# A fused FFN, attention and FFN block on eight cores: no repeated projections, the first part's orders changed, the bias additions of the tail moved

## The chip, the cores and the metric

The kernel runs on the eight cores of one Trainium2 chip. Each core has its own TensorE (PE), VectorE (DVE), ScalarE (ACT), GpSimd (Pool) and SyncE (SP, which only issues transfers here). Each core computes two of the sixteen sequences, with no traffic between cores. The metric is the device time of the slowest core in microseconds (us).

## What is computed

The reference, cut to what matters (x is 16 x 512 x 128, 16 heads of size 8, the hidden layer of the FFN has 512 units):

```python
x = L0_attn_x
x = x + 0.5 * ffn(layernorm(x), W1, b1, W2, b2)     # weights rounded to -1, 0, 1; exact gelu
x = x + attn(layernorm(x), wq, bq, wk, bk, wv, bv, wo, bo)
x = x + 0.5 * ffn(layernorm(x), W1, b1, W2, b2)

def attn(x, ...):
    q, k, v = proj(wq, bq), proj(wk, bk), proj(wv, bv)
    scores = einsum('bhqd,bhkd->bhqk', q, k) / sqrt(16)
    out = einsum('bhqk,bhkd->bhqd', softmax(scores), v)
    return out @ wo.T + bo
```

## The kernel before

A core's two sequences are called A and B. The program is written by hand as one stream of instructions for each engine, ordered by semaphores. An engine takes its own stream strictly in the order written, so a wait at one instruction holds back all that stands behind it.

**Stages.** The first part does the first FFN of A and of B, the projections of A, and, between the first scores, the projections of B. The middle is the attention: 8 groups of 4 heads (4 groups for each sequence), each group of 2 pairs of heads, each pair of 4 units of 128 rows, 64 units in all. The tail is the output projection and the second FFN of A, and then those of B in two halves ("pieces").

**A unit, twice.** Scores are computed once to find each row's maximum and once more, transposed, with the maximum already subtracted. `score(k)` is the first: two matmuls (L925) into one of two double banks; VectorE takes the row maxima with one reduction (`reduce_scores`, L675), which frees the bank. `shifted(u, s)` is the second (L948), one half s at a time into a ring of three banks; ScalarE turns it into probabilities (`exponential`, L490). `weighted` (L967) multiplies the probabilities by the values. TensorE runs `score` 9 units ahead of `shifted` (`LEAD`): `shifted_and_score(u, k)` issues `shifted(u, 0)`, `score(k)`, `shifted(u, 1)`.

**The way of a maximum.** After the fourth reduction of a pair v, Pool splits the maxima in two terms (`split_max`, L366 and L368); VectorE turns them with a transpose (`flip_max`, L682), which in the running loop stands one reduction later; SP and Pool each issue two transfers (`load_max` on SP, `send_max` on Pool, both L234), which lay the maxima beside the query rows. `shifted` of the pair's first unit waits for all four (`wait_max`). Pair 0 is needed at score 9, pair 1 at score 13, pair 2 at score 17.

**Rows.** The matmul operands of a group (`q_rows`, `k_rows`) are filled by SP's transfers from `q_parts` and `k_parts`, which hold a high and a low term of the projections (`parts_high` on ScalarE, `low_of_whole` on Pool, L342). Before that Pool clears them (`clear_rows`, L328). For the first group they are made on the spot from rows projected for it: ScalarE's `high_rows` (L453), then VectorE's `rows_out` (L631). EARLY is the first 128 columns of a tile, LATE the other 384, HALF the two halves.

**TensorE's first part**, at the places that matter: EARLY of the query rows, both halves of the key rows, LATE of the query rows, the query projection of A, a wait for the first FFN of B, the key projection of A, score 0. Between the scores stand the other projections (`project`, L873; `project_v`, L887). The bank `shared` holds B's value projection until ScalarE copies it (`whole_out(B, 2)`, L465); `weighted` then uses the bank. `hold_clock` repeats half of B's key projection into `shared`, a result that nobody reads.

**Pool's first part** is a long list: the inverse standard deviations (`inverse_std`, L317), clears, low terms, `add_to_v` (L336, the bias of the values), and the splits and sends in between.

**The tail of B** goes in two pieces: statistics, `inverse_std` on Pool (L418), `centred_piece` on VectorE (L787), transposes on TensorE (`turn_piece`, L1022), a high copy on ScalarE (`high_piece`, L558), a low term on VectorE (`low_piece`, L794), the hidden layer (`hidden_piece`, L1031 and L1032), the gelu, the output (L1039), the residual (L801). Pool adds the output bias to `res` for each piece (L422), once the piece has been normalised; the residual waits for that.

Of the kernel before, what the change touches and what calls it, by code (L numbers as in the profile page):

```python
# [24 lines left out]
CENTRED = 4  # L25
# [8 lines left out]
def build(nc, x, w1, w2, consts, out):  # L34
# [20 lines left out]
    with ExitStack() as ctx:  # L55
# [241 lines left out]
        def _(e):  # L297
# [77 lines left out]

            clear_v(A, 1)
            clear_rows(B, k_rows, slice(NG, NG + 1))
            inverse_std(A, att)
            ones_of_v(A)
            clear_rows(A, q_rows, slice(1, NG))  # L380
            inverse_std(B, att)
            low_of_whole(A, 0, q_parts, att[A].q_lo)
            e.wait_ge(q_rows_full, 1)
            e.tensor_tensor(q_rows[:, 0, 1, :], q_rows_whole[:, :], rows_high[:, 1, 1, :], ALU.subtract).then_inc(q_first[1], 1)
            low_of_whole(A, 1, k_parts, att[A].k_lo)
            clear_rows(B, k_rows, slice(NG + 1, NG + 2))
            split_max(0)
            clear_rows(B, q_rows, slice(NG, NG + 1))
            clear_rows(B, q_rows, slice(NG + 1, NG + 2))
            send_max(0)  # L390
            split_max(1)
            low_of_whole(B, 0, q_parts, att[B].q_lo)
            send_max(1)
            clear_rows(B, k_rows, slice(NG + 2, NG + 3))
            add_to_v(A)
            split_max(2)
            clear_rows(B, k_rows, slice(GROUPS - 1, GROUPS))
            send_max(2)
            low_of_whole(B, 1, k_parts, att[B].k_lo)
# [20 lines left out]
            for i in range(2):  # L420
                e.wait_ge(last.steps[i], CENTRED + T // 2)
# [4 lines left out]
        def _(e):  # L426
# [80 lines left out]
            high_rows(0, 0, HALF[0], k_rows_ps, 1, s_pair[1][:, 0, :], is_low_k, bk_low, k_rows_high)  # L507
            e.wait_ge(const_in, 16)
            high_rows(1, 0, EARLY, q_rows_ps, 1, st_bank[2], is_low_q, bq_low, q_rows_high)
            high_rows(0, 0, HALF[1], k_rows_ps, 2, s_pair[1][:, 1, :], is_low_k, bk_low, k_rows_high)  # L510
# [16 lines left out]
            whole_out(B, 2, shared)  # L527
# [5 lines left out]
            exponential(5, 2, 1)  # L533
            exponential(6, 3, 0)
# [49 lines left out]
        def _(e):  # L584
# [148 lines left out]
            reduce_scores(12)  # L733
            flip_max(2)
            reduce_scores(13)
# [92 lines left out]
        def _(e):  # L828
# [51 lines left out]

            def hold_clock():
                e.wait_ge(whole_done[B], 3)
                project_columns(B, wk_s, shared, HALF[0])
# [183 lines left out]
            project_columns(A, wk_rows[0], s_pair[1][:, 1, :], HALF[1]).then_inc(k_rows_ps, 1)  # L1067
            project_columns(A, wq_rows[0], st_bank[0], LATE).then_inc(q_rows_ps, 1)
            project(A, wq_s, st_bank[1], att[A].q_ps)
            e.wait_ge(first[B].done, T)  # L1070
            project(A, wk_s, shared, att[A].k_ps)
            score(0)
            e.wait_ge(q_first[0], 2)
# [163 lines left out]
```

## Time and profile before

| | us |
|---|---|
| median of 3 runs (141.75 to 142.11) | 142.01 |
| the profiled execution | 142.69 |
| its span on the slowest core, core 0 | 140.9 |
| spans of the other cores | 139.1 to 139.9 |
| busy: PE, DVE, ACT, POOL | 132.2, 108.6, 105.0, 68.7 |
| the same from 27 to 45 us | 16.94, 17.39, 16.27, 15.10 of 18 |
| the same from 45 to 109 us | 63.12, 60.95, 54.87, 27.61 of 64 |
| the same from 109 to 141 us | 29.00, 15.91, 19.89, 6.75 of 32 |

Times in the rows are microseconds from the start of the span, on the slowest core. A row of a timeline gives start, busy time, engine, line, operation, tile written and read, shapes, and the number of instructions merged in it; in brackets it has the idle time of that engine just before and what ended it. Matmuls are pipelined, so the busy time of a group includes the drain of its last one, which lies beside the next group. PEld is TensorE's loading of weights.

### The profile page before, as it was taken

How to read it: one execution, taken by the hardware profiler on the slowest of the kernel's cores; microseconds unless marked ns; L12 is line 12 of the kernel's file. 1: busy time of each engine (PE TensorE's matmuls, PEld its weight loads, DVE VectorE, ACT ScalarE, POOL GpSimd, SP SyncE). 2: the span in 40 equal slices, each digit the busy share in tenths (PEclk: the TensorE clock that was granted, in tenths of full speed). 3: DMA queues.
4: the chain of work that ended last, by engine and by line, in shares of the span. 5: the costliest groups of instructions: out<-in, count | busy, mean ns of one | idle time of the engine just before them, and what ended most of it. 6: DMA issues, size and time to landing. Idle time of an engine off the chain costs nothing.

```text
span 140.9 us, 3039 instructions; the slowest of 8 cores (139.1 to 140.9 us)
## 1 busy us (share of the span) xinstructions
PE 132.2 (94%) x1048; PEld 74.3 (53%) x1048; DVE 108.6 (77%) x202; ACT 105.0 (75%) x206; POOL 68.7 (49%) x117
## 2 busy tenths in 40 slices
PE   4968999998998999999999999999999999999992
PEld 4966999664743334334334333433334445359891
DVE  0755364999999899899899899899899615668711
ACT  4039463988999988888889789789789599953660
POOL 7837995569799897176133133134134121502500
PEclk9999999999999999999999999999999999999999
DMA  4850000131122311322311212211000000000012
GB/s 126 201 178 0 5 0 0 33 94 40 39 64 57 78 40 41 59 61 62 76 44 36 75 34 53 75 40 44 0 2 5 5 2 0 0 2 5 0 74 74
DMA packets 5895, 6.42 MB, mean 46 GB/s; under 512 B 2584, under 2 KB 3320, under 8 KB 5880
## 3 DMA queue, kind: packets, MB, share of 16 engines
q1 hardware_dynamic: 4856, 6.16, 17.0%
q0 software_dynamic: 1024, 0.07, 0.6%
q8 instruction: 8, 0.13, 0.4%
q14 instruction: 7, 0.06, 0.1%
HBM read 1.78 MB, written 0.52 MB: 16 GB/s over the span
## 4 chain that ended last, share of the span: by engine, by line
PE 43%; DVE 32%; issue 9%; POOL 7%; DMA 5%; ACT 1%; SPq 1%; DVEq 0%; POOLq 0%
DVE row_max L675 29%; PE shared L967 8%; PE st_bank L867 5%; DMA h<-in_w 5%; PE st_bank L948 4%; PE s_pair L978 3%; PE st_bank L1039 3%; PE shared L867 3%; PE st_bank L873 2%; PE s_pair L925 2%; DVE m_turned L682 2%; PE s_pair L839 2%; POOL q_rows L234 1%; PE s_pair L845 1%; POOL k_rows L328 1%
## 5 line engine op out<-in xcount | busy, mean ns | idle before, releaser
L675 DVE TENSOR_REDUCE row_max<-s_pair 128x2 f32<-128x1024 f32 x64 | 76.2, 1215 | 3.4 <-PE s_pair L925 2.3
L490 ACT ACTIVATE probs<-st_bank 128x512 f32<-128x512 f32 x122 | 66.0, 601 | 11.2 <-PE st_bank L948 6.9
L948 PE MATMUL st_bank<-q_rows,k_rows 64*128 64x512 f32 x122 | 44.2, 446 | 0.4 <-DMA q_rows<-m_turned 0.4
L925 PE MATMUL s_pair<-k_rows,q_rows 64*128 64x512 f32 x128 | 43.4, 453 | 0.6 <-DVE k_rows L631 0.4
L967 PE MATMUL shared<-probs,v_aug 128*32 128x256 f32 (+1 forms) x456 | 39.0, 417 | 0.1
L948 PEld LDWEIGHTS st_bank<-q_rows,k_rows 64*128 64x128 f32 x122 | 18.2, 185 | 25.2 <-ACT probs L490 19.3
L234 POOL DMA_DIRECT2D q_rows<-m_turned x32 | 18.6, 582 | 14.5 <-DVE m_turned L682 14.2
L967 PEld LDWEIGHTS shared<-probs,v_aug 128*32 128x32 f32 x456 | 9.3, 108 | 19.0 <-ACT probs L490 13.5
L925 PEld LDWEIGHTS s_pair<-k_rows,q_rows 64*128 64x128 f32 x128 | 17.2, 184 | 3.3 <-DVE k_rows L631 1.1
L366 POOL CAST m_stage<-row_max 128x8 fp32r<-128x8 f32 x16 | 3.0, 190 | 25.0 <-DVE row_max L675 25.0
L434 ACT ACTIVATE h<-s_pair,const 128x512 f32<-128x512 f32 x12 | 7.7, 689 | 5.6 <-PE s_pair L845 3.1
L317 POOL TENSOR_TENSOR rstd<-var_eps,minus_half 128x4 f32<-128x4 f32 x5 | 5.1, 1030 | 9.3 <-DVE var_eps L598 9.3
L895 PE MATMUL shared<-ones 128*128 128x128 f32 x32 | 6.6, 394 | 2.0 <-POOL ident L313 2.0
L867 PE MATMUL st_bank<-w_t,h 128*128 128x128 f32 x64 | 7.8, 275 | 0.0
L867 PEld LDWEIGHTS st_bank<-w_t,h 128*128 128x128 f32 x64 | 7.6, 192 | 0.1
L588 DVE BATCH_NORM_STATS2 stats<-res 128x6 f32<-128x128 f32 x20 | 4.3, 280 | 4.3 <-DMA res<-in_x 4.2
L895 PEld LDWEIGHTS shared<-ones 128*128 128x128 f32 x32 | 6.3, 302 | 2.0 <-POOL ident L313 2.0
L873 PE MATMUL st_bank<-x_t,const 128*128 128x256 f32 (+2 forms) x24 | 6.6, 397 | 0.1
L328 POOL MEMSET k_rows<- 128x1024 f32 (+1 forms) x5 | 6.5, 1300 | 0.0
L328 POOL MEMSET q_rows<- 128x1024 f32 (+2 forms) x4 | 6.3, 1602 | 0.0
L477 ACT ACTIVATE h<-h 128x512 f32<-128x512 f32 x2 | 1.3, 629 | 6.2 <-DMA h<-in_w 6.2
L978 PE MATMUL s_pair<-ident,o_sb 128*128 128x128 f32 x28 | 4.6, 285 | 0.9 <-DVE row_max L675 0.2
(140 smaller groups left out, 170.1 us busy)
## 6 DMA issues: line engine op xcount, KB each, us to landing
q_rows<-q_parts SPq DMA_DIRECT2D x28, 64.0 KB, 2.0
k_rows<-k_parts SPq DMA_DIRECT2D x28, 64.0 KB, 2.0
const<-in_consts SPq DMA_DIRECT2D x1, 640.0 KB, 7.7
res<-in_x SPq DMA_DIRECT2D x2, 256.0 KB, 3.4
h<-in_w SPq DMA_DIRECT2D x2, 256.0 KB, 6.8
q_rows<-m_turned SPq DMA_DIRECT2D x32, 2.0 KB
q_rows<-m_turned POOLq DMA_DIRECT2D x32, 2.0 KB, 1.7
out<-res SPq DMA_DIRECT2D x1, 256.0 KB, 2.0
```

The source lines that it names most:

```text
L234: e.dma_start(to[:, :, n, :], m_turned[n * BLOCK:n * BLOCK + 2 * PARTS * T, v % 2, :]).then_inc(landed, 16)
L328: i = e.memset(rows[:, groups, :, :].bitcast(F32), 0.0)
L434: e.activation(h[:, b, f, :], h_bank(f), ACT.Gelu, bias=b1_c[:, f:f + 1]).then_inc(ffn[b].h_ready, 1)
L490: e.activation(probs[:, v % PROB_SLOTS, kt, s, :], ring_bank(n)[:, :], ACT.Exp, scale=SCALE)\
L675: e.tensor_reduce(row_max[:, v % 2, :, t], score_bank(n)[:, :, :], AX.X, ALU.max).then_inc(s_used, 1)
L867: i = e.matmul(places[j], h[:, b, f, j * P:(j + 1) * P], w2_t[:, f, :], start=(f == 0 and j in starts), stop=(f == FT - 1), skip_group_che ...
L873: return e.matmul(bank[:, cols], weight, x_t[:, b, cols], start=True, stop=True)
L895: e.matmul(shared[:, 0:P], ones[:, :], ones[:, :], start=True, stop=True)
L925: i = e.matmul(score_bank(n)[:, s, :], q_rows[rows, g, hh, t * P:(t + 1) * P], k_rows[rows, g, hh, :], start=True, stop=True)
L948: e.matmul(ring_bank(n)[:, :], k_rows[rows, g, hh, kt * P:(kt + 1) * P], q_rows[rows, g, hh, :], start=True, stop=True).then_inc(bank_fill ...
L967: i = e.matmul(shared[VW * n:VW * n + VW, cols], v_aug[:, b, kt, GROUP * c + n, :], probs[:, slot, kt, s, cols], start=(kt == 0 and half = ...
L978: i = e.transpose(bank[:, j * P:(j + 1) * P], o_sb[:, j * P:(j + 1) * P], ident[:, :])
```

## The change

On TensorE the key projection of A, with its wait, moves ahead of LATE and of the query projection; score 3 moves ahead of A's value projection and score 8 ahead of the first half of B's. Both `hold_clock` calls go. The second half of B's value projection moves from behind score 8 to behind unit 11. ScalarE takes EARLY of the query rows ahead of the first half of the key rows, and copies B's value projection behind the sixth exponential instead of ahead of the first. VectorE's flip of pair 2 moves behind reduction 13. Pool's list is set anew between its first `inverse_std` of the attention and the split of pair 3; the instructions are the same, except that two clears which stood next to each other now stand apart. In the tail Pool's two additions both wait for both pieces.

```diff
@@ gpsimd
+            inverse_std(A, att)
             clear_v(A, 1)
+            clear_rows(A, q_rows, slice(1, NG))
+            ones_of_v(A)
+            inverse_std(B, att)
             clear_rows(B, k_rows, slice(NG, NG + 1))
-            inverse_std(A, att)
-            ones_of_v(A)
-            clear_rows(A, q_rows, slice(1, NG))
-            inverse_std(B, att)
             low_of_whole(A, 0, q_parts, att[A].q_lo)
+            low_of_whole(A, 1, k_parts, att[A].k_lo)
             e.wait_ge(q_rows_full, 1)
             e.tensor_tensor(q_rows[:, 0, 1, :], ...).then_inc(q_first[1], 1)
-            low_of_whole(A, 1, k_parts, att[A].k_lo)
+            clear_rows(B, q_rows, slice(NG, NG + 1))
             clear_rows(B, k_rows, slice(NG + 1, NG + 2))
             split_max(0)
-            clear_rows(B, q_rows, slice(NG, NG + 1))
-            clear_rows(B, q_rows, slice(NG + 1, NG + 2))
+            clear_rows(B, k_rows, slice(NG + 2, NG + 3))
             send_max(0)
             split_max(1)
+            clear_rows(B, q_rows, slice(NG + 1, NG + 2))
+            send_max(1)
             low_of_whole(B, 0, q_parts, att[B].q_lo)
-            send_max(1)
-            clear_rows(B, k_rows, slice(NG + 2, NG + 3))
             add_to_v(A)
+            low_of_whole(B, 1, k_parts, att[B].k_lo)
             split_max(2)
             clear_rows(B, k_rows, slice(GROUPS - 1, GROUPS))
             send_max(2)
-            low_of_whole(B, 1, k_parts, att[B].k_lo)
             clear_rows(B, q_rows, slice(NG + 2, GROUPS))
...
             for i in range(2):
-                e.wait_ge(last.steps[i], CENTRED + T // 2)
+                e.wait_ge(last.steps[0], CENTRED + T // 2)
+                e.wait_ge(last.steps[1], CENTRED + T // 2)
                 e.tensor_tensor(res[:, B, blocks(i), :], ...).then_inc(last.biased, 1)
@@ scalar
-            high_rows(0, 0, HALF[0], k_rows_ps, 1, ...)
             e.wait_ge(const_in, 16)
             high_rows(1, 0, EARLY, q_rows_ps, 1, ...)
+            high_rows(0, 0, HALF[0], k_rows_ps, 1, ...)
...
             whole_out(B, 1, st_bank[1])
-            whole_out(B, 2, shared)
             exponential(0, 0, 0)
...
             exponential(5, 2, 1)
+            whole_out(B, 2, shared)
             exponential(6, 3, 0)
@@ vector
             reduce_scores(12)
+            reduce_scores(13)
             flip_max(2)
-            reduce_scores(13)
@@ tensor
-            def hold_clock():
-                e.wait_ge(whole_done[B], 3)
-                project_columns(B, wk_s, shared, HALF[0])
...
             project_columns(A, wk_rows[0], s_pair[1][:, 1, :], HALF[1]).then_inc(k_rows_ps, 1)
+            e.wait_ge(first[B].done, T)
+            project(A, wk_s, shared, att[A].k_ps)
             project_columns(A, wq_rows[0], st_bank[0], LATE).then_inc(q_rows_ps, 1)
             project(A, wq_s, st_bank[1], att[A].q_ps)
-            e.wait_ge(first[B].done, T)
-            project(A, wk_s, shared, att[A].k_ps)
             score(0)
...
             project(A, wk_rows[1], st_bank[2], k_rows_ps)
+            score(3)
             e.wait_ge(whole_done[A], 1)
             project_v(A, st_bank[1])
-            score(3)
             score(4)
...
             project(B, wk_s, st_bank[1], att[B].k_ps)
+            score(8)
             project_v(B, shared, range(T // 2))
-            score(8)
-            project_v(B, shared, range(T // 2, T))
             shifted_and_score(0, 9)
             shifted_and_score(1, 10)
-            hold_clock()
             shifted_and_score(2, 11)
-            hold_clock()
+            project_v(B, shared, range(T // 2, T))
             shifted_and_score(3, 12)
```

## Rows read from the trace of the kernel before

**Rows 1.** Timeline of PE, units of the full stretch.
```profile
47.67 0.49 PE L948 MATMUL st_bank<-q_rows,k_rows 64*128 64x512 f32 x1
...
48.90 0.49 PE L948 MATMUL st_bank<-q_rows,k_rows 64*128 64x512 f32 x1
...
50.27 0.58 PE L925 MATMUL s_pair<-k_rows,q_rows 64*128 64x512 f32 x2
```
**Rows 2.** Timeline of PE, LATE with A's query projection, then A's key projection.
```profile
24.21 1.67 PE L873 MATMUL st_bank<-x_t,const 128*128 128x384 f32 x6
25.71 1.03 PE L873 MATMUL shared<-x_t,const 128*128 128x256 f32 x4
```
**Rows 3.** Timeline of ACT: LATE's high rows; B's value projection copied.
```profile
25.23 0.68 ACT L453 ACTIVATE rows_high<-st_bank,const 128x384 fp32r<-128x384 f32 x1
...
38.31 0.60 ACT L465 ACTIVATE h<-shared 128x512 f32<-128x512 f32 x1 [0.25 <-PE shared L887]
```
**Rows 4.** Timeline of DVE: B's first residual, LATE's rows, the second reduction.
```profile
23.42 0.69 DVE L625 SCALAR_TENSOR_TENSOR res<-shared,res 128x512 f32<-128x512 f32 x1 [1.79 <-PE shared L867]
...
26.46 0.61 DVE L631 SCALAR_TENSOR_TENSOR q_rows<-st_bank,const,rows_high 128x384 fp32r<-128x384 f32 x1
...
28.73 1.23 DVE L675 TENSOR_REDUCE row_max<-s_pair 128x2 f32<-128x1024 f32 x1 [0.29 <-PE s_pair L925]
```
**Rows 5.** Timeline of all engines: the first flip and the first shifted unit.
```profile
35.05 0.20 DVE L682 STREAM_TRANSPOSE m_turned<-m_stage 128x32 f32<-128x32 f32 x1
...
38.20 0.49 PE L948 MATMUL st_bank<-q_rows,k_rows 64*128 64x512 f32 x1
```
**Rows 6.** Timelines of PE and DVE: the second hold, score 12, reductions 10 to 12.
```profile
41.16 0.70 PE L873 MATMUL shared<-x_t,const 128*128 128x256 f32 x2
...
41.80 0.73 PE L925 MATMUL s_pair<-k_rows,q_rows 64*128 64x512 f32 x2
...
40.11 2.38 DVE L675 TENSOR_REDUCE row_max<-s_pair 128x2 f32<-128x1024 f32 x2
...
42.63 1.23 DVE L675 TENSOR_REDUCE row_max<-s_pair 128x2 f32<-128x1024 f32 x1
```
**Rows 7.** Timeline of POOL: the send of pair 1 to that of pair 2.
```profile
39.38 1.15 POOL L234 DMA_DIRECT2D q_rows<-m_turned  x2
...
41.44 1.29 POOL L336 TENSOR_TENSOR v_aug<-h,const 128x512 f32<-128x512 f32 x1
42.66 0.19 POOL L366 CAST m_stage<-row_max 128x8 fp32r<-128x8 f32 x1
...
43.07 0.95 POOL L328 MEMSET k_rows<- 128x1024 f32 x1
44.27 1.15 POOL L234 DMA_DIRECT2D q_rows<-m_turned  x2 [0.24 <-DVE m_turned L682]
```
**Rows 8.** Line 234 on POOL: landing of the pair issued at 39.38, then 49.41.
```profile
DMA to landing us min/median/max: 2.1/2.5/2.9
...
DMA to landing us min/median/max: 1.6/1.7/1.7
```
**Rows 9.** Timelines of DVE, POOL, ACT and PE: the two pieces of the tail.
```profile
129.94 0.61 DVE L787 SCALAR_TENSOR_TENSOR xn<-res,mean_var,rstd 128x128 f32<-128x128 f32 x2
130.88 1.07 DVE L787 SCALAR_TENSOR_TENSOR xn<-res,mean_var,rstd 128x128 f32<-128x128 f32 x2 [0.33 <-POOL rstd L418]
131.87 0.41 DVE L794 TENSOR_TENSOR x_lo<-shared,x_hi 128x256 fp32r<-128x256 f32 x1
...
130.81 0.72 POOL L422 TENSOR_TENSOR res<-res,b_half 128x256 f32<-128x256 f32 x1
...
131.17 0.38 ACT L558 ACTIVATE x_hi<-shared 128x256 fp32r<-128x256 f32 x1 [0.42 <-PE shared L1022]
...
132.38 0.36 PE L1031 MATMUL s_pair<-x_hi,w_t 128*128 128x256 f32 x1
```
**Rows 10.** Table of stretches: us, then PE, PEld, DVE, ACT, POOL busy, PEclk, DMA.
```profile
8.00:11.00 3.00, 1.49 (x12) 1.40 (x12) 1.50 (x6) 1.82 (x5) 0.21 (x1) 1.00 0.26 104
```

More of the change, by code:

```diff
@@ L506, in _ @@
             x_turned(A, st_bank[0:2], 2, range(1, 2))
-            high_rows(0, 0, HALF[0], k_rows_ps, 1, s_pair[1][:, 0, :], is_low_k, bk_low, k_rows_high)
             e.wait_ge(const_in, 16)
             high_rows(1, 0, EARLY, q_rows_ps, 1, st_bank[2], is_low_q, bq_low, q_rows_high)
+            high_rows(0, 0, HALF[0], k_rows_ps, 1, s_pair[1][:, 0, :], is_low_k, bk_low, k_rows_high)
             high_rows(0, 0, HALF[1], k_rows_ps, 2, s_pair[1][:, 1, :], is_low_k, bk_low, k_rows_high)
```

## The prediction

> **What bounds the kernel now.** I read the page's busy shares first, then the stretches of the middle and the start in order of time, then the last 14 us. From about 45 us on TensorE repeats one unit (two transposed score matmuls, one score matmul of 9 units later, half a weighted sum) every 1.23 us: the units' first matmuls stand at 47.67 and 48.90 [rows 1]. The third unit should bring its score at 50.13; it stands at 50.27, because the row maximum that frees its bank was late. These 0.14 us are TensorE's only stall there. A unit costs VectorE one reduction, and reductions follow each other in 1.15 (two in 2.38, one in 1.23 [rows 6]), so VectorE has slack in this stretch. So a delay of TensorE after 45 us reaches the end whole, and a delay of VectorE or Pool only if it makes TensorE wait. Before 45 us it is a chain of hand-overs: VectorE's reductions, the transfers of the maxima, and the first units. The tail is a chain through all engines, one pass per half sequence.
>
> **First part, TensorE order.** The key projection kA (four matmuls) moves ahead of LATE (the last 384 columns of the first query rows) and of the query projection. kA holds TensorE for 0.86 to 1.03 (its busy time is 1.03; of such a group 0.17 is the drain beside the next one, as in the group ahead of it, busy for 1.67 with 1.50 from its start to kA's) [rows 2]. LATE is 768 of the 1792 columns of that group, 0.64 us, and with the 0.17 of drain it ends at 25.02; with kA ahead of it at 25.9 to 26.05. ScalarE's copy of it began at 25.23 and takes 0.68 [rows 3], so it would end near 26.65 instead of 25.91. VectorE uses that copy at 26.46 [rows 4]: slack 0.55, slip 0.2 to 0.3. The new wait for the second sequence's first FFN residual stands ahead of kA; queued behind it are kA, LATE, the query projection and the first score. The residual ends at 24.11 (23.42 + 0.69 [rows 4]) and kA would issue at 24.21, so I allow 0.1 at most, inside the upper end. The slip is not absorbed: the first score's reduction follows LATE on VectorE, and the projection on which the second reduction waits (0.29 idle at 28.73 [rows 4]) needs LATE's rows. I take 0.3, since the wait for the residual works in the same direction. ScalarE's EARLY copy, put first, fills idle time and costs nothing; its constant's wait is long met, since TensorE passes the same wait sooner.
>
> **First part, the first maxima.** The first flip, at 35.05, slips by the same 0.3. Score 8 now comes ahead of the value projection's first half, which lets reduction 8 go earlier, but the gain isn't kept: the first shifted unit waits for the maxima of the first flip (38.20, that is 3.15 after it [rows 5]) and score 9 stands behind that unit. The first half of the value projection lies in this wait and costs nothing. So at reduction 9 VectorE is about 0.3 late.
>
> **The extra matmuls.** One hold (two matmuls, 0.70 from 41.16) stood ahead of the score at 41.80, which ends at 42.53; the reduction on it starts at 42.63, after a reduction that ended at 42.49, while neighbours start some 0.1 before the end of the one ahead [rows 6]. So the holds cost VectorE about 0.25. In the place of the second hold stands now the value projection's second half, of about the same length; what goes from the path is the first hold, and TensorE then reaches that score some 0.5 earlier, more than the 0.25. Against the 0.3 this leaves VectorE and the start of TensorE's full stretch 0 to 0.1 late. The copy of the projection's result (0.60 on ScalarE, like the one at 38.31 [rows 3]) moves behind the sixth exponential, close to the first weighted sum: another 0 to 0.15 there. It does not add to what follows, only to its floor.
>
> **Pool's order and the third flip.** This is the step that decides. The flip of pair 2 moves behind one more reduction (+1.15). On Pool, the send of pair 1 is now followed by three additions or subtractions, the split of pair 2, a clear, and only then the send of pair 2. Steps [rows 7]: send 1.15, addition 1.22 (41.44 to 42.66, start to start), split 0.41 (42.66 to 43.07), clear 0.95. From a send at 39.6 (39.38 plus about 0.23; the second flip follows reduction 8, which is a little less late than reduction 9): 39.6 + 1.15 + 3 x 1.22 + 0.41 + 0.95 = 45.77, where it was 44.27. The flip itself would allow about 45.5 (44.27 + 1.15 + 0.1), so the clear put ahead of the send costs 0.25. The second of the two issues comes 0.58 later, and a transfer lands 1.65 after its issue when nothing disturbs it [rows 8]: 48.0, and TensorE starts its matmul 0.1 later, 48.1. The unit that needs these maxima starts now at 47.67, so TensorE loses 0.43 there. Behind that wait stand score 17 and all later units; VectorE waits for them, but it has the slack. The 0.14 at 50.27 is no longer paid, because TensorE comes later than the reduction. Net for the middle: +0.29. Bounds: without the slip at the start the send is at 45.54 and the net is +0.06; if the landing takes 2.5 instead of 1.65, as the median of the pair before did [rows 8], it is +1.14. I take +0.29, the undisturbed landing, to which the later pairs are nearest. SP's queue changes in order nowhere, and the remaining clears and low parts moved on Pool (those of the second sequence's rows) are first used after 50 us; the first sequence's row clears end about 1 us later (one more clear of the length in [rows 7] stands ahead of them), which SP's row loads hide, since these wait longer still, for the query parts.
>
> **The tail.** VectorE's two normalisations of the last sequence's first half take 0.61, those of its second half 1.07; in the second case Pool's addition on the same tensor runs from 130.81, just ahead of them [rows 9]. With the addition behind both, the pair should take 0.61 and end at 131.49 instead of 131.95. Then ScalarE's copy, ending at 131.55 (131.17 + 0.38), is what the low part waits for: 131.60 instead of 131.87. TensorE's first hidden matmul, at 132.38 now, follows the low part, so 0.27 is gained, and from there to the end TensorE's chain has no other wait. If TensorE's transposes bind first, 0.15 is left. The additions then run beside the low parts, some 1.5 us long in all, and their result is needed by the last residuals only, after 136 us: cover of 3 us.
> The Trainium skill (SBUF — State Buffer, "Who interferes with whom") says that a VectorE instruction with two SBUF inputs contends with a Pool instruction that reads SBUF, and one with at most one such input doesn't. By that rule the trace agrees (1.07 against 0.61, two SBUF inputs) and the low part, which reads one input from PSUM, would not be slowed in the new place: the gain of 0.27 would stand whole.
>
> **Sum.** +0.29 in the middle and -0.27 in the tail: +0.02 on the profiled execution's 142.69 (span 140.9 and 1.8 around it). That execution lies 0.68 above the median of 142.01, because its slowest core started late; the difference carries over, so **142.0 us**.
>
> **Rivals.**
> *The start is absorbed and the third maxima arrive in time* (faster). If LATE's slip is taken up by ScalarE's earlier EARLY copy and Pool's send goes at the flip, TensorE keeps the 0.25 of the hold, gets back the 0.14, and gains 0.27 in the tail: 142.01 - 0.66 = 141.35. For it: removed work on a waiting chain. Against it: the 45.77 above, which is a sum of Pool's own work.
> *The third maxima land late* (slower). This one mechanism sits at the unit now at 47.67. One descriptor in a pair can be late: the pair issued at 39.38 took up to 2.9 [rows 8]. From a landing of 2.1 on the total is past +0.43; at 2.5 it is 142.01 + 1.14 - 0.27 = 142.9, at 2.9 143.3. For it: it happened to the pair just ahead. Against it: the later pair did not show it.
> *The holds held something.* The granted clock is 1.00 (2.4 GHz) also between 8 and 11 us, where TensorE is busy for 1.49 of 3 us [rows 10]; the new gaps here are 0.5 us at most. If it did fall to 1.2 GHz for some 2 us of matmuls, they would take 2 us longer: 144.0.
> The Trainium skill (TensorE: Matmul & The Clock Gate, Part 1) says that an idle TensorE falls back to half clock, which speaks against taking matmuls out; the trace of before shows no fall in this stretch.
> *The tail edit does not do what it says.* If the addition slows the low part as it slowed the normalisation (0.46), the gain of 0.27 turns into a loss of about 0.2: 142.5.
>
> **How the numbers follow.** A measurement of this kernel can tell about 0.3%, 0.43 us, from no change. Forecast 0.53 (within it); absorbed start 0.24 (faster); late landing 0.15, clock 0.05, tail contention 0.03 (slower, 0.23 together). The range takes in the faster rival (141.4) and the late landing at its middle price (142.9); beyond it are the worse landing, the clock and stacked gains.
>
> **What would show it.** Right: first score's reduction 0.2 to 0.3 later; no idle time ahead of reduction 12; TensorE waiting for the transfer of the maxima near 48.1 before the unit that follows; both normalisations of the second half at 0.6 together and the hidden matmul 0.27 sooner after them. Wrong: no such wait of TensorE, a clock below 1.00 between 37 and 45 us, a low part longer than 0.42, or a landing above 2.

## The result and the profile after

The changed kernel takes 144.78 us (median; 143.33 to 145.84) against 141.98: a ratio of 1.0154 (1.0108 to 1.02). Run once more beside a later experiment it took 145.44 (144.22 to 146.34), 1.0217 (1.017 to 1.0263). It is slower, outside the forecast range of 141.4 to 142.9. The ratios in this document are taken over the executions that the record counts as undisturbed, so they are not the quotients of the medians.

Page of the changed kernel (execution of 145.01 us): header, then the granted clock in 40 slices, then the fetches of instructions among the DMA queues (packets, MB, share).

```profile
span 143.2 us, 3033 instructions; the slowest of 8 cores (139.8 to 143.2 us)
...
PEclk9999999999999879999999999999999999999999
...
q8 instruction: 8, 0.13, 0.4%
q14 instruction: 7, 0.06, 0.1%
```

Span and clock by core, the same execution: one core is 2.4 beyond all others, and it alone has a clock below 1.000.

```profile
core 0: 143.2 us, clock 0.988
core 1: 140.2 us, clock 1.000
core 2: 139.8 us, clock 1.000
```

Timeline of PE, core 0, where [rows 1] had units at 47.67 and 48.90: TensorE waits 2.25 for the maxima of pair 2, which land at 48.58, and the next units come after 2.07 and 1.85 instead of 1.23.

```profile
45.77 0.64 PE L964 MATMUL shared<-probs,v_aug 128*32 128x256 f32 x8
48.67 0.65 PE L945 MATMUL st_bank<-q_rows,k_rows 64*128 64x512 f32 x1 [2.25 <-issue]
...
50.74 0.79 PE L945 MATMUL st_bank<-q_rows,k_rows 64*128 64x512 f32 x1
...
52.59 0.50 PE L945 MATMUL st_bank<-q_rows,k_rows 64*128 64x512 f32 x1
```

The same on core 2, which waits 0.83 and then keeps the step of 1.23:

```profile
47.14 0.46 PE L945 MATMUL st_bank<-q_rows,k_rows 64*128 64x512 f32 x1 [0.83 <-DMA q_rows<-m_turned]
...
48.38 0.49 PE L945 MATMUL st_bank<-q_rows,k_rows 64*128 64x512 f32 x1
```

Table of stretches, core 0 (columns as in [rows 10]): the clock is granted in full while TensorE waits and falls to half, 1.2 GHz, when it has begun to work again.

```profile
46.00:47.00 1.00, 0.41 (x8) 0.00 (x0) 1.00 (x2) 0.73 (x2) 1.00 (x1) 1.00 0.40 92
47.00:48.00 1.00, 0.00 (x0) 0.00 (x0) 0.39 (x2) 0.00 (x0) 0.57 (x3) 1.00 0.24 56
48.00:49.00 1.00, 0.33 (x2) 0.36 (x4) 0.00 (x0) 0.00 (x0) 0.80 (x2) 0.90 0.27 68
49.00:52.00 3.00, 3.00 (x20) 0.90 (x22) 1.23 (x2) 1.52 (x3) 2.40 (x4) 0.50 0.29 69
```

Timeline of POOL, core 0, and the landings of the pair sent there (line 234); they answer to [rows 7, 8].

```profile
38.13 1.15 POOL L234 DMA_DIRECT2D q_rows<-m_turned  x2
39.29 1.29 POOL L342 TENSOR_TENSOR q_parts<-h,q_parts 128x512 fp32r<-128x512 f32 x1
...
43.39 0.95 POOL L328 MEMSET k_rows<- 128x1024 f32 x1
44.28 1.15 POOL L234 DMA_DIRECT2D q_rows<-m_turned  x2
```

```profile
DMA to landing us min/median/max: 1.7/2.7/3.7
```

Timeline of DVE, core 0, for [rows 4, 6]: the second reduction follows the first by 1.67, and no gap is left ahead of reduction 12.

```profile
26.06 1.22 DVE L676 TENSOR_REDUCE row_max<-s_pair 128x2 f32<-128x1024 f32 x1
27.73 2.36 DVE L676 TENSOR_REDUCE row_max<-s_pair 128x2 f32<-128x1024 f32 x2 [0.46 <-PE s_pair L922]
...
37.91 5.76 DVE L676 TENSOR_REDUCE row_max<-s_pair 128x2 f32<-128x1024 f32 x5
```

Timeline of all engines in the tail, core 0, for [rows 9]:

```profile
133.50 0.62 DVE L788 SCALAR_TENSOR_TENSOR xn<-res,mean_var,rstd 128x128 f32<-128x128 f32 x2 [0.33 <-POOL rstd L418]
...
134.21 0.42 DVE L795 TENSOR_TENSOR x_lo<-shared,x_hi 128x256 fp32r<-128x256 f32 x1
134.26 1.42 POOL L423 TENSOR_TENSOR res<-res,b_half 128x256 f32<-128x256 f32 x2 [0.80 <-DVE xn L788]
...
134.74 0.36 PE L1028 MATMUL s_pair<-x_hi,w_t 128*128 128x256 f32 x1
```

Cut at the same five instructions, the two timelines show where the time went. Unit 8 is the first that needs pair 2.

| stretch | core 0 before, after | core 2 before, after |
|---|---|---|
| start to first reduction | 27.21, 26.06 | 25.52, 25.96 |
| to the first matmul of unit 8 | 20.46, **22.61** | 20.39, **21.18** |
| four units on | 5.06, **6.38** | 5.14, 4.93 |
| to the last transposed score | 67.37, 67.68 | 67.27, 67.23 |
| to the end | 20.77, 20.49 | 20.83, 20.49 |

All cores pay the second line: cores 1 to 7 take 21.1 to 21.5 there, against 20.4 to 20.9 before. Core 0 pays 2.15 there and then 1.3 for the clock. In ten executions of the changed kernel the mean clock lay below 0.995 on 15 of 80 cores, and on at least one in nine of the ten. The slowest core counts, so one is enough.

### The profile page after: what moved, and what is told of

Its sections match the earlier page's. It is cut to its first block, busy times and chain, and to the rows that moved or that the text cites. A ratio compares the mean times of both kernels' runs of the same rounds, so it can differ in the third digit from the quotient of the medians.

```text
span 143.2 us, 3033 instructions; the slowest of 8 cores (139.8 to 143.2 us)
## 1 busy us (share of the span) xinstructions
PE 133.3 (93%) x1044; PEld 74.2 (52%) x1044; DVE 108.6 (76%) x202; ACT 104.7 (73%) x206; POOL 68.7 (48%) x117
## 3 DMA queue, kind: packets, MB, share of 16 engines
q1 hardware_dynamic: 4856, 6.16, 17.4%
## 4 chain that ended last, share of the span: by engine, by line
PE 57%; DVE 26%; issue 10%; DMA 2%; ACT 1%; POOL 1%; SPq 0%; DVEq 0%; POOLq 0%; ACTq 0%
DVE row_max L676 24%; PE shared L964 11%; PE st_bank L945 7%; PE st_bank L868 5%; PE s_pair L922 5%; PE shared L892 5%; PE s_pair L975 3%; PE st_bank L874 3%; PE st_bank L1036 3%; PE shared L868 2%; DMA q_rows<-m_turned 2%; PE s_pair L840 2%; DVE m_turned L683 1%; PE s_pair L846 1%; PE s_pair L1044 1%
## 5 line engine op out<-in xcount | busy, mean ns | idle before, releaser
L945 PE MATMUL st_bank<-q_rows,k_rows 64*128 64x512 f32 x122 | 45.2, 453 | 3.0 <-issue 3.0
L964 PE MATMUL shared<-probs,v_aug 128*32 128x256 f32 (+1 forms) x456 | 39.6, 422 | 0.1
L922 PEld LDWEIGHTS s_pair<-k_rows,q_rows 64*128 64x128 f32 x128 | 17.3, 187 | 3.7 <-DVE row_max L676 1.5
L874 PEld LDWEIGHTS st_bank<-x_t,const 128*128 128x128 f32 x24 | 4.2, 189 | 2.0 <-issue 0.6
```

Of the source, the lines that this page charges most:

```text
L874: return e.matmul(bank[:, cols], weight, x_t[:, b, cols], start=True, stop=True)
L922: i = e.matmul(score_bank(n)[:, s, :], q_rows[rows, g, hh, t * P:(t + 1) * P], k_rows[rows, g, hh, :], start=True, stop=True)
L945: e.matmul(ring_bank(n)[:, :], k_rows[rows, g, hh, kt * P:(kt + 1) * P], q_rows[rows, g, hh, :], start=True, stop=True).then_inc(bank_fill ...
L964: i = e.matmul(shared[VW * n:VW * n + VW, cols], v_aug[:, b, kt, GROUP * c + n, :], probs[:, slot, kt, s, cols], start=(kt == 0 and half = ...
```

## The experiments

A "fall" is a core execution with a mean clock below 0.995.

**e1: pair 2 early.**
```diff
             reduce_scores(12)
+            flip_max(2)
             reduce_scores(13)
-            flip_max(2)
...
             send_max(1)
-            low_of_whole(B, 0, q_parts, att[B].q_lo)
             add_to_v(A)
-            low_of_whole(B, 1, k_parts, att[B].k_lo)
             split_max(2)
-            clear_rows(B, k_rows, slice(GROUPS - 1, GROUPS))
             send_max(2)
+            low_of_whole(B, 0, q_parts, att[B].q_lo)
+            low_of_whole(B, 1, k_parts, att[B].k_lo)
+            clear_rows(B, k_rows, slice(GROUPS - 1, GROUPS))
             clear_rows(B, q_rows, slice(NG + 2, GROUPS))
```


> The changed kernel, with pair 2's maxima sent early: the flip stands behind reduction 12 again, and on Pool the send of pair 2 follows the addition to the values and the split at once; the two low parts and the clear come behind it. Theory (the late send of pair 2 makes TensorE wait, and this wait lets the clock fall on some cores): no wait of TensorE ahead of unit 8, whose first matmul comes near 46.3 instead of 47.14 on the undisturbed cores; no core below a clock of 0.998; 141.3 (140.9 to 141.7). Rival (the clock falls because the repeated projections are gone): one or two cores still at 0.988 and some 2.5 longer, 143 to 145.

146.2 (145.2 to 146.78), 1.0256 (1.0186 to 1.0326), 16 falls of 32. Both theories missed. Pair 2 cost TensorE 0.64 at most, but what I had moved now stood ahead of pair 3. Timelines of DVE, then PE, core 5:

```profile
49.74 0.21 DVE L683 STREAM_TRANSPOSE m_turned<-m_stage 128x32 f32<-128x32 f32 x1 [2.55 <-POOL m_stage L368]
```
```profile
46.36 0.49 PE L945 MATMUL st_bank<-q_rows,k_rows 64*128 64x512 f32 x1
...
51.12 0.51 PE L922 MATMUL s_pair<-k_rows,q_rows 64*128 64x512 f32 x2 [1.80 <-DVE row_max L676]
```

Unit 8 came at 46.36, but VectorE then waited 2.55 for Pool's split of pair 3 and TensorE 1.80 for VectorE; that core's granted clock is 0.78 between 52 and 54. Four of the five falls of this execution come after this wait for pair 3 (1.26 to 1.80): a wait at another place, with another releaser, is followed by falls too. The fifth, on core 6, begins at 11.3, in the start, and its own wait of 1.80 here brought none.

**e2: the wait filled**, ahead of `wait_max` for unit 8 and behind the wait for its bank:
```diff
+                if u == 8 and s == 0:
+                    for _ in range(3):
+                        project_columns(A, wk_s, ring_bank(n), HALF[0])
```


> The changed kernel, with three matmuls of 256 columns (about 1.05 in all), whose result nobody reads, put ahead of the wait for pair 2's maxima. The wait itself stays. Theory (the clock falls because TensorE stands still in this wait): no core below 0.998, the slowest core's span 140.0 to 141.5, 142.2 to 143.0. Rival (the whole loss is the lateness of the maxima, and the clock is a side effect that costs little): the slowest core is still 142 or more, 144 to 145.

143.49 (142.65 to 144.78), 1.009 (1.0058 to 1.0122), 1 fall of 80. The fill (six instructions in the trace, busy from 46.68 to 48.24 on core 0) covered the wait, and the falls all but went, nearly as the theory had it; the time is above its 143.0. In the profiled execution no pair 2 took longer than 2.5 to land, so the fill covered waits of about 1 there. That it also keeps the clock through waits of 2 rests on the count over ten executions, not on a trace. The loss that is left is the fill's: unit 8 starts when it ends, at 48.17, 21.83 after the first reduction (20.46 before).

**e3: the holds put back**, into the half of the bank that is overwritten later.
```diff
             shifted_and_score(1, 10)
+            project_columns(B, wk_s, shared, HALF[1])
             shifted_and_score(2, 11)
+            project_columns(B, wk_s, shared, HALF[1])
```


> The changed kernel, with two repeats of half of B's key projection put back, ahead of and behind unit 2 (into the half of the bank that the second half of the value projection overwrites later). Theory (the late pair 2): nothing is mended; 144 to 145.5, TensorE still waits 0.5 or more ahead of unit 8, clock 0.988 on one or two cores. Rival (the holds kept the clock): no core below 0.998, 142.0 to 142.6.

142.9 (142.71 to 143.43), 1.0039 (1.0007 to 1.007), no fall in 80: for the clock the rival was right, for the wait the theory (0.68 to 0.97 on every core); the time lies between the two. **e4: the kernel before with pair 2 late**; the flip behind reduction 13 and
```diff
+            send_max(1)
             low_of_whole(B, 0, q_parts, att[B].q_lo)
-            send_max(1)
-            clear_rows(B, k_rows, slice(NG + 2, NG + 3))
             add_to_v(A)
+            low_of_whole(B, 1, k_parts, att[B].k_lo)
             split_max(2)
             clear_rows(B, k_rows, slice(GROUPS - 1, GROUPS))
             send_max(2)
-            low_of_whole(B, 1, k_parts, att[B].k_lo)
+            clear_rows(B, k_rows, slice(NG + 2, NG + 3))
```


> The kernel before, with the flip of pair 2 behind reduction 13 and Pool's list from the send of pair 1 to that of pair 2 in the changed kernel's order; the repeated projections, the first part's order and the tail are those of before. Theory (the late pair 2 is the cause, with or without the holds): the send of pair 2 near 45.5, TensorE waits 0.5 to 1.5 ahead of unit 8, a clock near 0.988 on some cores, 143.5 to 145.5. Rival (the holds kept the clock): the wait of 0.5 to 1 costs its own length only, clock 1.000 on all cores, 142.3 to 143.

142.98 (142.62 to 143.52), 1.0056 (1.003 to 1.0083), waits of 0.50 to 0.75, no fall in 80: the rival again. So either the holds keep the clock or these waits were too short. e11 tells these apart.

**e11: the kernel before, holds in, with a wait of 2**: e4, and
```diff
             clear_rows(B, k_rows, slice(GROUPS - 1, GROUPS))
+            clear_rows(B, q_rows, slice(NG + 2, GROUPS))
             send_max(2)
             clear_rows(B, k_rows, slice(NG + 2, NG + 3))
-            clear_rows(B, q_rows, slice(NG + 2, GROUPS))
```


> The kernel before, holds and all, with pair 2 later still than in the fourth experiment: in front of its send stands one more clear (1.82), so that TensorE waits some 2.2 to 2.6 ahead of unit 8 on every core. Theory (a long wait lets the clock fall, with or without holds): at least 6 of 8 cores at 0.988 or below, 146 to 148. Rival (the holds, some 5 us ahead, keep the clock): all cores at 0.998 or more, and the time is that of the fourth experiment with 1.8 added, 144.5 to 145.

145.3 (145.01 to 146.16), 1.0286 (1.0251 to 1.032), 15 falls of 24, in one execution on all eight cores. Timeline of PE, then table of stretches, core 3:

```profile
48.43 0.46 PE L948 MATMUL st_bank<-q_rows,k_rows 64*128 64x512 f32 x1 [2.28 <-issue]
```
```profile
47.00:48.00 1.00, 0.00 (x0) 0.00 (x0) 0.00 (x0) 0.00 (x0) 0.96 (x2) 1.00 0.41 97
...
51.00:53.00 2.00, 2.00 (x16) 0.59 (x12) 1.08 (x1) 0.92 (x3) 0.99 (x2) 0.50 0.42 107
```

The holds do not keep the clock; the wait loses it. In the profiled executions the falls between 45 and 55 us followed waits of 1.26 to 2.40, and none followed one of 1.18 or less; of equal waits some were followed by a fall and some not (core 4 of e11: 2.31, clock 1.000). What decides between them stays open.

**e5: pair 2 early, Pool's list spread.** The flip as in e1, and
```diff
             send_max(1)
-            low_of_whole(B, 0, q_parts, att[B].q_lo)
             add_to_v(A)
-            low_of_whole(B, 1, k_parts, att[B].k_lo)
+            low_of_whole(B, 0, q_parts, att[B].q_lo)
             split_max(2)
-            clear_rows(B, k_rows, slice(GROUPS - 1, GROUPS))
             send_max(2)
-            clear_rows(B, q_rows, slice(NG + 2, GROUPS))
+            low_of_whole(B, 1, k_parts, att[B].k_lo)
+            clear_rows(B, k_rows, slice(GROUPS - 1, GROUPS))
...
                 if v == 3:
+                    clear_rows(B, q_rows, slice(NG + 2, GROUPS))
+                elif v == 4:
                     clear_v(B, 0)
...
```


> The changed kernel with pair 2's maxima sent early as in the first experiment, but with Pool's list spread: ahead of the split of pair 2 stand the addition to the values and the query low part, between the send of pair 2 and the split of pair 3 only the key low part and one clear (2.2 in all instead of 5.7); the last row clear goes behind the send of pair 3, the clears of B's values behind that of pair 4, their bias addition behind that of pair 5. The holds stay out. Theory (any wait of TensorE of more than about 1.2 between 45 and 52 us lets its clock fall, and the holds matter only by where the waits lie): no wait over 0.6 there, no core below 0.998, 141.3 (140.9 to 141.8). Rival (without the holds the clock falls in this stretch, whatever the waits): some cores at 0.988, 143.5 to 145.

142.08 (141.77 to 142.84), 1.0009 (0.999 to 1.0027), no fall in 96 without any holds. With pair 2 early and Pool's list spread the whole loss is gone. The expected 141.3 did not come: the median core gained 0.2, but core 7 of the profiled execution still waited 1.18 for a late landing. Line 234 on POOL, cores 0 and 7:

```profile
DMA to landing us min/median/max: 1.6/1.7/1.7
```
```profile
DMA to landing us min/median/max: 1.7/2.8/4.0
```

**Why landings are late.** The trace keeps the fetches of instructions among its transfers: large ones (q8, 16384 bytes) and small ones (q14, 8192 bytes). Start of the fetches against the second issue of pair 2 on Pool:

```
kernel, core     issue   large   small   last landing, after the issue   TensorE waits
before, 0        44.84   40.39   45.84   47.20   2.36                    -
after, 2         44.78   40.55   45.57   47.05   2.27                    0.83
after, 1         44.52   44.45   45.31   47.11   2.59                    1.14
after, 0         44.87   46.03   45.73   48.58   3.71                    2.25
e5, 7            43.32   44.56   44.58   47.28   3.96                    1.18
e7, 5            45.02   42.19   40.00   46.67   1.65                    0.22
e7, 6            45.35   46.60   40.20   49.04   3.69                    2.23
e9, 1            45.03   38.44   39.76   46.69   1.66                    0.23
e17, 4           45.18   46.43   45.93   49.00   3.82                    2.40
e17, 6           45.66   46.94   46.45   49.06   3.40                    1.96
```

With no fetch beside it, the second transfer lands in 1.7. With the small one starting 0.8 to 1.3 after the issue it takes 2.2 to 2.6. With the large one starting 0.6 to 1.3 after the issue it takes 2.9 to 4.0; that is so on all 21 cores of the 20 profiled executions on which the fetch starts there. The packets show how. On core 0 of the changed kernel 30 of the transfer's 32 packets ended by 46.21; the last two started at 47.38 and 47.44, as the large fetch of 46.03, which took 1.37, came to its end. In e3 the large fetch started at least 0.39 ahead of the issue on every core, and in e4 5.2 to 5.7 ahead, which is why their waits stayed short. **e7 and e8** put idle instructions at the head of one stream, Pool's in e7 and SP's in e8:
```diff
-            e.wait_ge(set_up, 2)
+            for _ in range(25):
+                e.wait_ge(set_up, 2)
```


> The changed kernel with 24 more instructions early in Pool's stream (waits on a semaphore that has long been reached), where Pool is idle. It tells whose instructions the small fetch (8192 bytes) near 45.6 us carries, beside which the last descriptor of pair 2 lands 0.6 behind the others. Theory (it is Pool's stream): the fetch moves some microseconds earlier, pair 2 lands within 0.1 on all its descriptors where no other fetch runs, and TensorE's wait becomes 0.1 to 0.5. Rival (another engine's): the fetch stays within 0.3 of 2.1 behind the flip of pair 2, and the wait is 0.75 or more.

> The changed kernel with 24 more instructions of the same kind early in SP's stream. Theory (the small fetch near 45.6 us carries SP's stream): it moves some microseconds earlier, and pair 2's wait becomes 0.1 to 0.5. Rival (another engine's): the fetch stays within 0.3 of 2.1 behind the flip of pair 2, and the wait is 0.75 or more.

In e7 the small fetch moved from about 45.6 to between 39.7 and 41.2 on all cores. Six cores waited 0.92 or less, four of them 0.37 or less; the two with the large fetch 1.22 and 1.25 after the issue waited 2.32 and 2.23, and their clock fell (146.91, one execution). In e8 nothing moved (144.65, one execution, waits 0.87 to 1.97). So the small fetch is Pool's. **e9** moves both, the large one by TensorE's stream:
```diff
             clear_v(A, 0)
+            for _ in range(24):
+                e.wait_ge(set_up, 2)
...
+            for _ in range(32):
+                e.wait_ge(set_up, 3)
             e.wait_ge(w_step, 2)
             hidden(A, first)
```


> The changed kernel with nothing moved but the fetches: 24 idle instructions early in Pool's stream (behind its first clears) and 32 early in TensorE's, ahead of a wait of 0.9 there. Theory (the send of pair 2 stands where both streams are fetched, and a descriptor that lands beside a fetch comes 0.6 to 2 late; that, not the 0.5 by which the send itself is later, makes the long wait and so the clock's fall): the large fetch comes by 43 on all cores and the small one near 40, pair 2 lands within 0.2 on all descriptors, TensorE waits 0 to 0.4 ahead of unit 8, no core below 0.998, 141.8 (141.4 to 142.4). Rival (the later send is enough): cores still at 0.988, 143.3 to 145.

142.04 (141.58 to 143.76), 1.0038 (1.0013 to 1.0062), the large fetch at 37.9 to 39.5 on all cores, pair 2 within 1.7, waits of 0.25 at most ahead of unit 8. No order was changed, so of the changed kernel's loss the fetches carry most. But 4 of 80 fell, in executions of which no trace was kept. **e14** is e9 with e3's holds:

> e9's kernel (the changed one with the fetches moved) with the two repeats of half of B's key projection put back as in e3. Theory (the holds do nothing for the clock but shift the waits): 2 to 6 of 96 core executions fall, as 4 of 80 did in e9, and the time is e9's with 0.1 to 0.5 added. Rival (the holds do keep the clock where short waits are left, near 37 and 41 us): none falls, 142.0 to 142.5.

142.74 (142.27 to 146.35), 1.0052 (1.0024 to 1.008), 5 falls of 104: the holds prevent none. In its profiled execution both falls begin near 11 us. Table of stretches, core 0:

```profile
8.00:10.00 2.00, 1.31 (x11) 1.07 (x10) 1.81 (x7) 0.44 (x1) 0.40 (x1) 1.00 0.57 202
10.00:12.00 2.00, 0.38 (x2) 0.30 (x2) 1.21 (x5) 2.00 (x7) 0.92 (x1) 0.77 0.02 10
12.00:14.00 2.00, 1.83 (x4) 1.49 (x5) 0.35 (x1) 0.30 (x1) 1.92 (x4) 0.50 0.00 0
```

That core waited 1.02 and 1.46 there. My idle instructions for TensorE stand at this place, and the second of these waits is 1.02 to 1.46 on the cores of e14, but 0.93 at most in the changed kernel. The five kernels that have them fell in 17 of 464, the kernel before in 7 of 968 (left out are three executions, two of the kernel before and one of e10, in which two to four cores fell to between 0.82 and 0.93). So the remedy may bring falls of its own; that was not tried apart. It is not the only way to one: e1 (core 6) and e15 (core 1) fell near 11 us without idle instructions, after waits of at most 0.67 and 0.84.

**e10, e13 and e16** use such instructions in e5 (24 for Pool and 32 for TensorE; 16 and 16) and, e13, in the kernel before with the new tail (12 and 28).

> The fifth experiment's kernel (pair 2 sent early, Pool's list spread) with the same idle instructions as e9. Theory: its slowest core was always one whose pair 2 landed beside the large fetch (core 7 of the profiled execution waited 1.18, the others 0 to 0.3); with that fetch earlier the slowest core comes to 139.5, and the time to 141.4 (141.0 to 141.8). Rival (the slowest core is set by its late start, and the fetch hits another transfer instead): 141.9 to 142.3.

> The kernel before with the changed tail, and 28 idle instructions early in TensorE's stream and 12 in Pool's. In the kernel before the large fetch (38.8 to 40.4) stands beside the landing of pair 1, which comes up to 1.6 late, so that TensorE waits 0.4 to 1.0 near 41 us. Theory (fetches beside landings are what makes them late): the large fetch comes near 36 to 37, the small one between 41 and 42.5, pair 1 lands within 0.1 on all descriptors, the wait near 41 goes; VectorE's reductions bind next, so that 0.2 to 0.4 of it is left: 141.3 (141.0 to 141.6). Rival (VectorE binds there anyway): 141.5 to 141.9, like e12.

> The fifth experiment's kernel with 16 idle instructions in TensorE's stream and 16 in Pool's, so that both fetches fall between the landing of pair 1 (40.4) and the send of pair 2 (42.5); in e10 they fell at 38.5 and 39.8, and pair 1 landed 0.5 to 1.3 late for it. Theory: pairs 1 and 2 land within 0.1 on all descriptors, no wait of TensorE over 0.35 between 30 and 60 us, no clock falls, 141.5 (141.2 to 141.8). Rival (without holds the clock falls now and then): 2 or more of 96 fall, and these runs take 142.5 to 143.5.

e10: 141.88, 1.0003 (0.9982 to 1.0025), 1 fall of 88. e13: 142.25, 1.0039 (1.001 to 1.0067), 5 of 96. e16: 142.04, 1.0001 (0.9976 to 1.0026), 2 of 96. None gains, and all three theories missed. Pair 2 landed in 1.7 in all, but the large fetch came at 37.7 to 39.9 in each of them, also where 36 or 41 was meant, and pair 1 landed late instead (40.5 to 42.4).

**e6: the kernel before without the holds**; **e12: with the new tail alone**; **e15: with the new first order alone** (the hunks of the diff for these parts).

> The kernel before without the holds: they go, score 8 stands ahead of the first half of B's value projection, the second half behind unit 11, and its copy behind the sixth exponential, as in the changed kernel; the first part's order, Pool's list, the flip of pair 2 and the tail are those of before. Theory (late pair 2 makes the waits, the holds none): pair 2 lands about when TensorE needs it, no wait over 0.6, clock 1.000, 141.7 (141.3 to 142.2). Rival (the holds kept the clock): cores at 0.988, 143 to 145.

> The kernel before with the changed tail alone: both of Pool's bias additions wait for both pieces. Theory (the addition slowed the second pair of normalisations): that pair takes 0.6 instead of 1.07, the hidden matmul comes 0.27 sooner after it, 141.75 (141.5 to 141.95). Rival (the additions now slow the low parts, and nothing is gained): 142.0 to 142.3.

> The kernel before with the first part's order alone: A's key projection and its wait ahead of LATE, ScalarE's EARLY copy first. Prediction's step: the first reductions 0.2 to 0.3 later and nothing gained, 142.0 to 142.4. From the two traces (first to second reduction 1.67 instead of 1.52): 0.15 later, 141.9 to 142.2. Rival (VectorE's slack further on takes it up): 141.7 to 142.0.

e6: 142.22, 1.0022 (0.9994 to 1.0051), waits up to 0.62 ahead of unit 8, 2 falls of 80. The holds can go at no cost that can be measured, and nothing is gained.

But e6 also shows what brings the large fetch to pair 2. Its profiled execution has this fetch 17.0 to 23.8 after the end of B's first residual, the changed kernel 17.8 to 23.2. In the kernel before, e4, e11 and e12, which keep the holds, B's value projection and the start as they were, it is 16.2 to 17.3 on all 32 cores. So taking matmuls out of TensorE's first part, or moving them behind unit 11, puts its fetch later, as idle instructions ahead put it earlier (e9). In e6 pair 2 then lands in up to 3.4, but its send is early enough to bear it. Late pair 2 alone (e4, 1.0056) and moved matmuls alone (e6, 1.0022) cost less; the full loss came only with both.

e12: 141.6, 0.999 (0.9976 to 1.0005); the pair of normalisations takes 0.61, as predicted, but a time 0.15 below before can't be told from no change. e15: 142.92 (142.5 to 144.65), 1.0056 (1.0035 to 1.0077), worse than any case expected. Timeline of POOL, core 2:

```profile
26.45 1.28 POOL L342 TENSOR_TENSOR q_parts<-h,q_parts 128x512 fp32r<-128x512 f32 x1 [1.21 <-ACT h L467]
...
34.40 1.39 POOL L234 DMA_DIRECT2D q_rows<-m_turned  x2
```

With A's key projection ahead, ScalarE's copy of the query projection starts 0.88 later (25.69 instead of 24.81 on core 2). In the old list Pool idles for it, 1.21 instead of 0.28, and all that follows is late: the send of pair 0 stands 8.85 behind the first reduction instead of 8.36, reduction 9 12.55 instead of 11.79. In the changed kernel a clear fills that idle time and one clear less stands ahead of the send (8.51), and reduction 9 comes at 11.84. So there the new list, and score 8 put ahead, pay for the new order.

**e17 and e18**: the changed kernel again, and e5 with the first part's order of before.

> The changed kernel itself, on the chip of e18. Theory: in 1 of 6 to 1 of 10 of its core executions the clock falls (5 of 32 so far), so that most executions have at least one such core: 143.5 to 145. Where TensorE waits 1.9 or more ahead of unit 8, the large fetch starts 0.9 to 1.3 after the second issue of pair 2; where it starts elsewhere the wait is 0.7 to 1.2. Rival (its slowness was one chip's): 142.0 to 142.8, no core at 0.988.

> The fifth experiment's kernel (no holds, pair 2 early, Pool's list spread, changed tail) with the first part's order of before on TensorE and ScalarE. Theory (the new order costs 0.15 at the second reduction, which nothing takes up once the holds are gone): second reduction 1.52 after the first instead of 1.67, 141.9 (141.5 to 142.1), just ahead of e5 and not to be told from the kernel before. Rival (the slowest core is set by a late landing, whatever the order): 142.1 to 142.5.

e17: 10 falls of 48, in every execution; in the profiled one the two waits above 1.9 go with a large fetch 1.25 and 1.28 after the issue, the other six (0.91 to 1.04) with one 0.2 to 3.0 ahead of it. e18: 142.07, 0.9993 (0.9958 to 1.0029), 1 fall of 96. No version beat the kernel before by more than can be measured.

## Why the prediction was wrong

**What bounds the kernel: right.** Of the 0.79 that core 2 lost ahead of unit 8 the next four units gave back 0.21, where 0.14 was forecast; the rest reached the tail.

**TensorE's order: mis-sized.** The end of B's first residual is a fixed point for this: what follows it, up to the send of pair 2, repeats within 0.04 on all cores of a kernel. From there LATE's rows come 0.24 later on VectorE (2.58 against 2.34), as forecast. The first reduction comes only 0.08 later (3.18 against 3.10), the second and the first flip 0.24, reduction 9 0.12 instead of 0.3. The send of pair 1, to which the sum adds 0.23, is not later at all (15.25 against 15.27): the second flip is 0.24 later with the new order alone (e15) and 0.24 earlier with score 8 and the matmuls moved (e6). Behind the first score this order costs more by itself (0.8 at reduction 9 in e15), by a path that I had not followed, ScalarE's copy and then Pool's list.

**The extra matmuls: right in their price.** From reduction 9 to the end of reduction 12 it is 4.63 instead of 4.85, 0.22 for a predicted 0.25. That their going also moves TensorE's fetch was a term put at nothing.

**Pool's order and the third flip: the step that failed**, in its last term. Pool's own work was right: from the send of pair 1 to that of pair 2 it took 6.16, for a predicted 6.17 (45.77 less 39.6). As the slip of 0.23 was not there, the send came 21.42 after the residual, where 21.66 was predicted (45.77 less 24.11). Then "I take +0.29, the undisturbed landing, to which the later pairs are nearest": the second transfer took 2.2 to 3.7, not 1.65, because the two fetches of instructions ran beside it (e9 moves them, and it lands in 1.65), and unit 8 lost 0.79 on core 2 and 2.15 on core 0, not 0.43. I had bounded it by the pairs ahead and behind; the row of pair 2 itself stood in the same view of the kernel before. Line 234 on POOL, 44 to 46 us, before:

```profile
DMA to landing us min/median/max: 1.7/2.0/2.4
```

It was late there too, beside Pool's fetch, and nobody waited for it. With 2.4 the sum would have been 142.8. Without the fetches (e9) unit 8 comes 23.73 after the residual on all cores, 0.18 later than on core 0 before, which is near the lower bound that the prediction gave for no slip (0.20 before the 0.14 is taken off).

**The rivals.** The late landing happened (0.15 was too little): 2.2 to 2.6 on seven cores, near the prices named for 2.1 and 2.5, and 3.7 on core 0, beyond the 2.9 that I had priced. It brought the clock with it, which I had as a rival of its own at 0.05, tied to the holds and dismissed since "the new gaps here are 0.5 us at most". The gap was the landing's. Half the clock cost core 0 1.3 (6.38 against 5.06 for four units), its longer wait 1.4 beyond core 2's. The Trainium skill (TensorE: Matmul & The Clock Gate, Part 1) says that an idle TensorE falls back to half clock; the runs agree (1 fall of 80 with the wait filled in e2, 15 of 80 with it idle), and it is the wait to which the rule applies, not the missing matmuls.

**The tail: right.** The hidden matmul follows the second pair of normalisations by 1.24 instead of 1.50, 0.26 for a predicted 0.27, and from the last transposed score to the end it is 0.28 less on core 0. The Trainium skill (SBUF — State Buffer, "Who interferes with whom") says that a VectorE instruction with two SBUF inputs contends with a Pool instruction that reads SBUF, and one with at most one SBUF input does not; the trace agrees: 0.62 for the pair without Pool's addition beside it, and 0.42 for the low part, with one input from PSUM, beside it.

## What to carry to other kernels

Before a transfer is moved, read the landing of that very transfer in the old trace, on every core, not its neighbours'; a late landing that nobody waited for becomes a wait as soon as its slack goes. Where a wait of TensorE grows from tenths to two microseconds, price the clock with it, and remember that the slowest of eight cores needs only one. Instructions added to a stream or taken out of it move its fetches, so look where they fall afterwards. When work is moved on a full engine, follow it to the next deadline behind it: in e1 the cure of pair 2 broke pair 3.

## What was not expected of the hardware

A fetch of instructions holds back single packets of a small transfer: by 0.5 to 1.0 beside 8192 bytes, by 1.3 to 2.3 where one of 16384 bytes starts 0.6 to 1.3 after the issue. Its place differs from core to core in one execution (large fetch at 40.4 to 46.0 in the changed kernel), so one and the same program takes longer on some cores than on others; what makes the cores differ was not found. And a core's clock can fall near 11 us, in the start, also without idle instructions there (e1, e15).
